# Issuing the 64-row products of six layers side by side on the two halves of the rows

**Profile.** The page is one execution under the profiler, slowest core; times in us unless marked ns, Lnnn a source line. Parts: engine busy times, 40 slices in busy tenths (PEclk is TensorE's granted clock), DMA queues, the critical chain, the costliest instruction groups (busy, mean ns, idle before and its releaser), DMA issues. The chain is left out here.

```text
span 408.7 us, 8904 instructions; the slowest of 8 cores (398.4 to 408.7 us)
## 1 busy us (share of the span) xinstructions
PE 372.9 (91%) x3554; PEld 292.2 (72%) x3582; DVE 195.6 (48%) x663; ACT 158.1 (39%) x436; POOL 70.6 (17%) x118
## 2 busy tenths in 40 slices
PE   6898798888888999999999999999999999998995
PEld 3676566666764886778677867887778677876895
DVE  2051132171012954496449644955486449554641
ACT  1435411322543632264226423632264226422750
POOL 0000001930003410042004200420042004200340
PEclk9999995995998989999999999989999999899999
DMA  7999596000002240235022402240225022000000
GB/s 189 328 319 337 176 280 243 1 2 0 2 0 92 90 176 2 55 127 178 2 73 109 176 2 87 95 176 2 58 124 178 2 68 114 2 2 0 2 2 14
DMA packets 5769, 39.72 MB, mean 97 GB/s; under 512 B 736, under 2 KB 1376, under 8 KB 3680
## 3 DMA queue, kind: packets, MB, share of 16 engines
q1 hardware_dynamic: 5728, 39.15, 28.1%
HBM read 39.02 MB, written 0.13 MB: 96 GB/s over the span
## 5 line engine op out<-in xcount | busy, mean ns | idle before, releaser
L91 PE MATMUL psum<-zeros 128*128 128x512 bf16 (+1 forms) x360 | 100.8, 396 | 4.7 <-POOL zeros L219 1.3
L91 PEld LDWEIGHTS psum<-zeros 128*128 128x128 bf16 x388 | 38.6, 102 | 31.5 <-issue 7.8
L1084 POOL TENSOR_TENSOR squared<-kk 128x260 f32<-128x260 f32 x6 | 3.7, 621 | 132.4 <-ACT kk L1438 132.4
L1042 ACT ACTIVATE squared<-centred 128x130 f32<-128x130 f32 x24 | 6.1, 303 | 40.9 <-DVE centred L1027 40.9
L1498 ACT ACTIVATE mix_rectified<-psum 128x130 f32<-128x130 f32 x36 | 9.0, 280 | 21.2 <-PE psum L1281 21.2
L1286 PE MATMUL psum<-mix_hidden,late_weights 128*128 128x130 f32 x144 | 17.1, 275 | 0.0
L1286 PEld LDWEIGHTS psum<-mix_hidden,late_weights 128*128 128x128 f32 x144 | 16.6, 191 | 0.0
L1277 PE MATMUL psum<-xx,late_weights 128*128 128x130 f32 x72 | 11.6, 284 | 3.5 <-DVE xx L1417 3.5
L1421 DVE TENSOR_TENSOR mix_hidden<-mix_rectified 128x130 f32<-128x130 f32 x36 | 9.3, 295 | 11.0 <-ACT mix_rectified L1498 11.0
L148 ACT ACT_TABLE_LOAD x7 | 9.0, 1283 | 14.4 <-PEq L428 4.6
L1277 PEld LDWEIGHTS psum<-xx,late_weights 128*128 128x128 f32 x72 | 9.4, 190 | 6.5 <-DVE xx L1417 6.5
(11 more groups left out here) (414 smaller groups left out, 947.5 us busy)
## 6 DMA issues: line engine op xcount, KB each, us to landing
late_weights<-late_dram SPq DMA_DIRECT2D x6, 1797.0 KB, 7.6
early_weights<-early_dram SPq DMA_DIRECT2D x6, 1744.5 KB, 7.8
tok_weights_then_experts<-experts_dram SPq DMA_DIRECT2D x1, 5388.0 KB, 23.0
ffn_weights<-ffn_dram SPq DMA_DIRECT2D x1, 2757.0 KB, 31.6
tok_weights_then_experts<-tok_dram SPq DMA_DIRECT2D x1, 2304.0 KB, 20.4
tok_weights_then_experts<-tok_dram SPq DMA_DIRECT2D x1, 1536.0 KB, 10.8
relu_weights<-relu_dram SPq DMA_DIRECT2D x1, 1059.0 KB, 24.0
moe_weights<-moe_dram SPq DMA_DIRECT2D x1, 931.0 KB, 37.3
```

The costliest lines, as they stand in the source:

```text
L91: pe.matmul(psum[:, bank, 0:columns], zeros[:, 0:128], zeros[:, 0:columns], start=True, stop=True)
L1042: act.activation(sq[:, m], xc[:, m], ACT.Square).then_inc(sm[p + "_squared"], 1)
```

**Starting point.**

| | before |
|---|---|
| median of 3 runs | 412.04 us (409.46 to 412.23) |
| the profiled execution, slowest core: its time, the span | 408.7 us |
| cores, spans | 398.4 to 408.7 us |
| TensorE busy, matmul / weight load | 372.9 us (91%) / 292.2 us (72%) |
| VectorE / ScalarE / GpSimd busy | 195.6 (48%) / 158.1 (39%) / 70.6 us (17%) |
| mean granted TensorE clock of the slowest core | 0.949 |
| channel mix of one layer, 246 to 252 us | TensorE busy 5.83 of 6 us |
| mixes and first products, 258 to 264 us | TensorE busy 5.95 of 6 us |
| gram, 264 to 267 us | TensorE 3.00, VectorE 2.83 of 3 us |

**Reference program.**

```python
def time_mix(x, v_first, p, is_first_layer):      # x: 16 x 65 x 192
    xx = token_shift(x) - x
    xr, xw, xk, xv, xa, xg = (x + xx * p['x_' + n] for n in "rwkvag")
    r = xr @ p['W_r']
    w = -softplus(-(p['w0'] + tanh(xw @ p['w1']) @ p['w2'])) - 0.5
    k = xk @ p['W_k']
    v = xv @ p['W_v']
    v = v + (v_first - v) * sigmoid(p['v0'] + xv @ p['v1'] @ p['v2'])   # not in the first layer
    a = sigmoid(p['a0'] + xa @ p['a1'] @ p['a2'])
    g = sigmoid(xg @ p['g1']) @ p['g2']
    ...                                            # 3 heads of 64: kk, decay, wkv7 over 65 steps, group norm, bonus
    return y * g @ p['W_o'], v_first

def channel_mix(x, p):
    xx = token_shift(x) - x
    k = x + xx * p['c_x_k']
    return square(relu(k @ p['W_ck'])) @ p['W_cv']  # 192 -> 768 -> 192

for i in range(6):
    att, v_first = time_mix(layer_norm(x, ...), v_first, p, i == 0)
    x = x + att
    x = x + channel_mix(layer_norm(x, ...), p)
```

**Modification.** The last 64 rows of K and R are issued one after the other, K on rows 0 to 63 and R on rows 64 to 127, R's accumulation begun by them and ended by its 128-row product; R gets two banks for it. w2 and a2 alternate in the same way, as do the ends of v1 and g1. The last 64 rows of V, W_o and W_ck are given 64 rows of the array; in W_o and W_ck the odd output tiles take the upper half, and the weights are packed twice for that. The gram products of systems 0 and 1 are interleaved.

```diff
-            K_BANK, R_BANK, A2_BANK, V_BANK, V2_BANK, G2_BANK = 1, 5, 4, 2, 6, 3
+            K_BANK, R_BANKS, A2_BANK, V_BANK, V2_BANK, G2_BANK = 1, (5, 6), 4, 2, 6, 3
...
+                        def wide_rows(out, w, m, name, start):
+                            return pe.matmul(out, w[:, 0, 128 * m:128 * m + 128], mixed[name][:, :], start=start, stop=not start)
+
+                        def half_rows(out, w, m, pair, j, start):
+                            return pe.matmul(out, w[half(j), 1, 128 * m:128 * m + 128], mixed[pair][half(j)], start=start, stop=not start)
...
-                            return [pe.matmul(bank_of(O_BANKS[m]), wl("W_o")[:, 1, 128 * m:128 * m + 128], src[:, 1], start=False, stop=not first)
+                            return [pe.matmul(bank_of(O_BANKS[m]), wl("W_o")[half(m), 1, 128 * m:128 * m + 128], src[half(m), 1], start=False, stop=not first)
...
-                        projection(K_BANK, we("W_k"), "x_k", "x_k x_r").then_inc(sm["k_made"], 1)
+                        for m in range(2):
+                            wide_rows(both(K_BANK)[:, m], we("W_k"), m, "x_k", True)
+                            last = half_rows(both(K_BANK)[:, m], we("W_k"), m, "x_k x_r", 0, False)
+                            half_rows(bank_of(R_BANKS[m]), we("W_r"), m, "x_k x_r", 1, True)
+                        last.then_inc(sm["k_made"], 1)
...
-                        for last in widen([bank_of(n) for n in W2_BANKS], we("w2"), low_wa):
-                            last.then_inc(sm["w2_made"], 1)
-                        widen([both(A2_BANK)[:, m] for m in range(2)], we("a2"), low_wa)[1].then_inc(sm["a2_made"], 1)
+                        for m in range(2):
+                            pe.matmul(bank_of(W2_BANKS[m]), we("w2")[half(0), 128 * m:128 * m + 128], low_wa[half(0)], start=True, stop=True
+                                      ).then_inc(sm["w2_made"], 1)
+                            last = pe.matmul(both(A2_BANK)[:, m], we("a2")[half(1), 128 * m:128 * m + 128], low_wa[half(1)], start=True, stop=True)
+                        last.then_inc(sm["a2_made"], 1)
                         pe.wait_ge(*at("mixed", 6))
-                        projection(R_BANK, we("W_r"), "x_r", "x_k x_r").then_inc(sm["r_made"], 1)
+                        for m in range(2):
+                            last = wide_rows(bank_of(R_BANKS[m]), we("W_r"), m, "x_r", False)
+                        last.then_inc(sm["r_made"], 1)
                         pe.wait_ge(*at("mixed", 8))
-                        pe.matmul(LOW_V, we("v1")[:, 0], mixed["x_v"][:, :], start=True, stop=False)
-                        pe.matmul(LOW_V, we("v1")[:, 1], mixed["x_v x_g"][:, :], start=False, stop=True).then_inc(sm["v1_made"], 1)
+                        wide_rows(LOW_V, we("v1"), 0, "x_v", True)
+                        half_rows(LOW_V, we("v1"), 0, "x_v x_g", 0, False).then_inc(sm["v1_made"], 1)
+                        half_rows(LOW_G, we("g1"), 0, "x_v x_g", 1, True)
                         pe.wait_ge(*at("mixed", 9))
-                        pe.matmul(LOW_G, we("g1")[:, 0], mixed["x_g"][:, :], start=True, stop=False)
-                        pe.matmul(LOW_G, we("g1")[:, 1], mixed["x_v x_g"][:, :], start=False, stop=True).then_inc(sm["g1_made"], 1)
+                        wide_rows(LOW_G, we("g1"), 0, "x_g", False).then_inc(sm["g1_made"], 1)
                         pe.wait_ge(*at("w2_tanh", 2))
-                        projection(V_BANK, we("W_v"), "x_v", "x_v x_g").then_inc(sm["v_made"], 1)
+                        for m in range(2):
+                            wide_rows(both(V_BANK)[:, m], we("W_v"), m, "x_v", True)
+                            last = half_rows(both(V_BANK)[:, m], we("W_v"), m, "x_v x_g", 0, False)
+                        last.then_inc(sm["v_made"], 1)
                         pe.wait_ge(*at("v1_copied", 1))
+                        pe.wait_ge(*at("r_copied", 1))
...
-                        for h in SYSTEMS:
+                        for hs in ((0, 1), (2,)):
                             for j in range(NB):
-                                pe.matmul(psum[:, GRAM[h], 128 * j:128 * j + 128],
...
+                                for h in hs:
+                                    p = rows(h)
+                                    pe.matmul(psum[:, GRAM[h], 128 * j:128 * j + 128],
+                                              bk[p, h // 2, 2 * j:2 * j + 2].rearrange("p a t -> p (a t)"),
+                                              ar[p, h // 2, j].rearrange("p a t -> p (a t)"), start=True, stop=True)
                             for j in range(NB):
-                                last = pe.matmul(psum[half(j), GRAM[h], 256:320], ar[rows(h), h // 2, j, 0], bk[rows(h), h // 2, 3 * j],
-                                                 start=True, stop=True)
-                            last.then_inc(sm["gram_made"], 1)
+                                for h in hs:
+                                    p = rows(h)
+                                    last = pe.matmul(psum[half(j), GRAM[h], 256:320], ar[p, h // 2, j, 0], bk[p, h // 2, 3 * j],
+                                                     start=True, stop=True)
+                                    if j == NB - 1:
+                                        last.then_inc(sm["gram_made"], 1)
...
-                                pe.matmul(bank_of(HID[m]), wl("W_ck")[:, 1, 128 * m:128 * m + 128], xx[:, 1], start=False, stop=True
+                                pe.matmul(bank_of(HID[m]), wl("W_ck")[half(m % 2), 1, 128 * m:128 * m + 128], xx[half(m % 2), 1], start=False, stop=True
...
-                        act.activation(r[:, :], both(R_BANK), ACT.Copy).then_inc(sm["r_copied"], 1)
+                        act.activation(r[:, :], banks_of(R_BANKS), ACT.Copy).then_inc(sm["r_copied"], 1)
...
-        late.append(pack(LATE_FIELDS, {"vec": vecs(LATE_VECS), "W_o": rows2(wide(p["W_o"])), "W_ck": rows2(p["W_ck"]),
+        late.append(pack(LATE_FIELDS, {"vec": vecs(LATE_VECS), "W_o": twice(wide(p["W_o"])), "W_ck": twice(p["W_ck"]),
```

More of the change, by code:

```diff
@@ L1107, in _, with widen @@
                         at = counted(layer)
[L1108 to L1118, removed]
+                        def wide_rows(out, w, m, name, start):
+                            return pe.matmul(out, w[:, 0, 128 * m:128 * m + 128], mixed[name][:, :], start=start, stop=not start)
+                        def half_rows(out, w, m, pair, j, start):
+                            return pe.matmul(out, w[half(j), 1, 128 * m:128 * m + 128], mixed[pair][half(j)], start=start, stop=not start)
+                        def widen(outs, w, src, at=slice(0, 128)):
+                            return [pe.matmul(out, w[at, 128 * m:128 * m + 128], src[at, :], start=True, stop=True) for m, out in enumerate(outs)]
                         def head_sums(weights, src, banks, ready, made):
@@ L1169, in _ @@
                         pe.wait_ge(*at("rk_factors", 2))
-                        for h in SYSTEMS:
+                        for hs in ((0, 1), (2,)):
                             for j in range(NB):
-                                pe.matmul(psum[:, GRAM[h], 128 * j:128 * j + 128],
-                                          bk[rows(h), h // 2, 2 * j:2 * j + 2].rearrange("p a t -> p (a t)"),
-                                          ar[rows(h), h // 2, j].rearrange("p a t -> p (a t)"), start=True, stop=True)
-                            for j in range(NB):
-                                last = pe.matmul(psum[half(j), GRAM[h], 256:320], ar[rows(h), h // 2, j, 0], bk[rows(h), h // 2, 3 * j],
-                                                 start=True, stop=True)
-                            last.then_inc(sm["gram_made"], 1)
+                                for h in hs:
[3 more added lines that the diff above has]
+                                              ar[p, h // 2, j].rearrange("p a t -> p (a t)"), start=True, stop=True)
+                            for j in range(NB):
+                                for h in hs:
[4 more added lines that the diff above has]
+                                        last.then_inc(sm["gram_made"], 1)
                         pe.wait_ge(*at("v_new", 1))
```

**Estimate beforehand.** The prediction took TensorE to bound the kernel where the change acts, busy 5.83 of 6 us in the channel mix stage. W_ck +0.39, K +0.47 and W_o +0.1 summed to +0.95 us a layer, 5.7 in six: 417.5 us, range 408 to 424.

**After the run.** Slower: a run takes 1.5% more time than it did.

| | before | after |
|---|---|---|
| median of the runs | 411.94 us (409.46 to 412.23, 4 runs) | 417.78 us (416.11 to 419.56, 4 runs) |
| ratio to before, 95% interval | | 1.015 (1.0104 to 1.0196), that is 4.3 to 8.1 us more |
| span of the profiled execution, slowest core | 408.7 us | 415.0 us |
| one layer, median over the cores | 40.97 us | 42.2 us |
| TensorE busy, matmul | 372.9 us | 378.7 us |

What follows compares the result with a forecast made beforehand.

Steps and rivals of the forecast that it cites:

- The price of a change of shape: On TensorE, going between 128-row and 64-row products: 0.12 us each, somewhat less than the 0.15 shown by gram rounds.
- The overlap of two products on opposite halves: 64-row product pairs on TensorE: only one's second pass overlaps the other's first, three slots for four, 0.11 us saved.
- Forecast +0.39 us a layer: W_ck in the channel mix: six changes cost 0.72 us, three slots save 0.33, each layer.
- K, forecast +0.47 us a layer: K's signal to the waiting ScalarE: nine slots and three changes, 1.36 us, against eight slots, 0.89.
- V gets four changes and no partner, but its readers have slack.: V's products on TensorE: four unpaired changes of shape, with no cost to the layer counted.
- W_o, forecast +0.1: The last W_o products: +0.1 us a layer.
- The gram systems: Two systems save some 0.7 us of TensorE; VectorE takes 0.9 us each, one by one, so hardly anything reaches the end.
- The sum: All terms over the layer: +0.95 us a layer, 5.7 us in six.
- The rival, that a change of rows alone costs nothing: W_ck gives its 0.33 us and the rest about 0.1 a layer, kernel 409.4 us; no chance of its own given.

**Why the prediction was right, and where its steps were off.**

The prediction gave 417.5 us, and 417.78 was measured, against 411.94 before. The main cause is the one it named: TensorE pays for every change between products on 128 rows and products on 64, here 0.2 us each, and the change makes 20 of them a layer. That outweighs what the paired half-row products save, and a layer's path grew by 1.26 us. The runs show that cause and give it another size, and one step of the prediction fell. A slot below is the 0.111 us of one full pass; every product here takes two passes.

- **The price of a change of shape was taken as 0.12 us; it is 0.2.** Four passes over all rows are followed by the next group after 0.64 us in place of 0.44, and two unpaired half-row passes after 0.42 in place of 0.22. With all of W_ck's halves put on the same rows, so that changes are all that is left, a pair of output tiles cost 1.28 us against 0.89. Before the change the rounds of gram products had nearly shown it: 0.90 us for a round with two changes. The prediction counted 0.60 of work in it and kept 0.15 a change, then rounded that down; but its two 64*64 products start within 0.01 us of each other, so the work is 0.55 and a change between those shapes 0.18. The Trainium skill, "TensorEngine Tiling (Array Packing)", section "Key Properties", states that changing the tiling mode, and not merely the tile, drains TensorE; by that rule every one of these alternations costs and the step from K's halves to w2's does not. The trace agrees: w2 starts 0.33 us behind the start of K's half rows, where a group on 128 rows behind such a group starts after 0.43.
- **The overlap of two products on opposite halves was taken as three slots for four; it is two.** w2 and a2 start together, pass by pass, and with W_ck's halves all on rows 0 to 63 its half-row group took 0.64 us in place of 0.43, and the kernel 423.07 us. The reason given was that a product's two passes go out one after the other; they do, but each goes out together with the other product's. The kernel before had it in the row that the prediction read as 24 ns a pass: its eight 64x64 passes start in two groups of four, 0.02 us within a group and 0.1 us from one to the next.
- **These two errors offset each other in W_ck.** Forecast +0.39 us a layer (six changes, less three slots), measured +0.53: six changes of 0.2 against six slots saved. With W_ck alone put back on all rows its stretch took 3.70 us as before the change, in place of 4.23, and the kernel 414.65 us.
- **K, forecast +0.47 us a layer, measured +0.59.** Three changes stand ahead of K's signal at the higher price, and eight slots where the prediction counted nine. ScalarE's series behind it moved by just that (from kk to the ar tile, an operand of the gram products, it is 4.20 us in both). But with K, w2, a2 and R put back on 128 rows the kernel gained nothing, 417.49 us.
- **The step that fell: "V gets four changes and no partner, but its readers have slack."** They have only the slack that K's delay gives them. With K on time the first gram result came 0.66 us later behind the ar tile, with ScalarE idle 0.76 us for V; only with v1, g1 and V back too did the stretch from a layer's first mixed input to the first gram result fall, from 10.47 to 10.01 us, and the kernel took 415.42 us. Two chains run side by side: with both late the stretch is 0.46 us longer than before, with V's alone 0.53.
- **W_o, forecast +0.1, measured +0.28 us a layer.** One change lies ahead of its last products: 4 slots, a change and 2 slots are 0.87 us, against 6 slots, 0.67. The other 0.09 us is that these products start later, behind the bonus's products with W_o and the two changes around them. W_o was not put back alone.
- **The gram systems: right that hardly anything reaches the end.** VectorE, 0.85 us a system, sets the pace. Done alone, with R in two banks, the interleave even took 0.5% more (412.22 us, against 410.13 for the kernel before on that chip), with no stretch longer by its median and 20 layers of 48 in place of 8 with a half-clock stretch. The prediction had nothing on the clock.
- **The sum.** Forecast 0.95 us a layer, 5.7 in six; the traces show 1.26 and 7.6, and the times 5.8 with an interval of 4.3 to 8.1. That the median hit the forecast so closely is thus partly luck: each term on the path (K, W_o, W_ck) was forecast too small. Against them stands -0.13 us a layer ahead of the first gram result, which the prediction did not have: two VectorE operations take 0.92 us in place of 1.04 with GpSimd's `gain_gate` beside them starting later.
- **The rival, that a change of rows alone costs nothing (409.4 us),** is out by the 0.2 us above. The loss does shrink when the shape changes less often: with W_ck's 128-row products all issued first and its half-row pairs after them, the same products took 18 slots and one change up to the last of them, and the kernel 414.14 us. That is no better than W_ck on all rows, as TensorE then waits 0.25 us for the first hidden tile.

Left open: by what VectorE's and GpSimd's operations lengthen each other ahead of the first gram result, and what brings the half-clock stretches. TensorE's idle time behind the gram products does not suffice: with everything from K to V put back the same two gaps of 0.4 us stand there, and 9 layers of 48 had such a stretch, against 20 with the interleave alone.

**What to carry to other kernels.**

Two products on opposite halves of the rows do cost one, but count the changes of tile shape first: here a pair of 64-row, 130-column f32 products saved 0.22 us and a change into the shape and one out of it cost 0.4, so by these numbers pairing pays from two pairs in a row (0.44 against 0.4), not from one, and half-row products without a partner among full-row ones never. Even the three pairs in a row of W_ck gained the kernel nothing over full rows, as the reader of the first tile then waited. Group the full-row products and the half-row products of a stage instead of alternating them, as far as the order of the readers allows. And when undoing a part gains nothing, look for a second chain of the same length before calling the part harmless.

**What the runs showed of the hardware.**

- A change between 128*128 and 64*128 costs TensorE 0.2 us each way. Half of it stands ahead of a group, whose first pass starts 0.2 us behind the pass before it in place of 0.11; the other half stands behind that first pass, which shows 0.375 us in place of 0.275, and the second starts 0.21 us after it.
- f32 products on opposite halves of the rows overlap wholly: w2 and a2 start within 0.01 us of each other, each at the rate of a full-row one (0.11 us a pass). A half-row product alone is no faster than a full one: unpaired, four passes took 0.64 us, 0.44 and the change.
- A fall to half clock (granted clock 0.50) in the solve lengthens a stretch of 4.36 us by 1.0 to 2.3 us. With 20 such layers of 48 in place of 8 the kernel took half a per cent more, while no median in the layer moved.
